# Table load, root order, key stacks and idle TensorE products in a fused two-block transformer kernel

### Which function is being tuned?

```python
x = x + attn_a(layernorm(x), w_attn, w_proj, adapter_wte, gating)   # 32 heads, rope, causal
x = x + ffn(layernorm(x), W_base, b_base, W_router, b_router, lora_A, lora_B)
x = x + attn_b(layernorm(x), Wqk_w, Wqk_b, Wv_w, Wv_b, Wo_w, Wo_b)  # 8 heads of 16
x = x + ffn(layernorm(x), W_base, b_base, W_router, b_router, lora_A, lora_B)

def layernorm(x, eps=1e-5):
    return (x - mean(x)) / sqrt(var(x) + eps)

def attn_b(x, ...):
    attn = softmax(q @ k.T) / sqrt(128)
    return (attn @ v) @ Wo_w.T + Wo_b

def ffn(x, ...):
    weights = sparsemax(x @ W_router.T + b_router)
    return x @ W_base.T + b_base + einsum(x @ lora_A, weights, lora_B)
```

### Which lines change?

- ScalarE takes one root of a constant at the start, before any data are there; the first root no longer loads the table.
- In the first norm ScalarE takes the root of tile t + 1 before it writes the scaled rows of tile t, not after.
- ident16, the bf16 identity, is written by GpSimd, not by VectorE (the counts of c_set move by one).
- ScalarE issues the transfers of the key stacks of heads 0 to 2 of group 0, after its last cast of the keys; SyncE issues those of the query stacks only.
- `pe_idle` multiplies ident16 by itself, 512 columns a product, into a bank whose content isn't read. It is called in the second attention (3, 4, 3 and 2 products) and in the own norm (3, 24, 4 and 8).

```diff
--- before.py
+++ after.py
@@ -180,7 +180,7 @@
         stats = norm("stats", [P, TT, 2, 6], F32)
         mv = norm("mv", [P, TT, 2], F32)
         rs = norm("rs", [P, 4, TT], F32)
-        eps = norm("eps", [P, 1], F32)
+        eps = norm("eps", [P, 2], F32)
 
 
 
@@ -568,8 +568,10 @@
             pool.affine_select(out=mask_max[:, HALF - P:HALF], in_=mask_max[:, HALF - P:HALF], compare_op=ALU.is_ge, fill=MASKED,
                                **row_minus_column).then_inc(c_set, 1)
             pool.wait_ge(c_set, 9)
+            pool.tensor_copy(ident16[:], ident[:]).then_inc(c_set, 1)
+            pool.wait_ge(c_set, 10)
             pool.memset(raw(kst[96:98, :, :]), 1.0).then_inc(c_set, 1)
-            pool.wait_ge(c_set, 10)
+            pool.wait_ge(c_set, 11)
             pool.memset(raw(vst[:, :, :, 2 * HD:VROW]), 1.0).then_inc(c_set, 1)
             for t in range(TT):
                 pool_first_scale(pool, t)
@@ -581,11 +583,12 @@
         def act_start(act):
 
             act.wait_ge(c_set, 6)
+            act.activation(eps[:, 1:2], eps[:, 0:1], ACT.Sqrt)
             act_first_root(act, 0)
             for t in range(TT):
-                act_first_scaled(act, t)
                 if t + 1 < TT:
                     act_first_root(act, t + 1)
+                act_first_scaled(act, t)
                 if t:
                     act_first_norm_hi(act, t - 1)
                 if t in FIRST_WEIGHTS_AT:
@@ -598,7 +601,6 @@
         def dve_start(dve):
 
             dve.wait_ge(c_set, 9)
-            dve.tensor_copy(ident16[:], ident[:])
             for t in range(TT + 3):
                 if t < TT:
                     dve.wait_ge(x_ld[t // 2], 16)
@@ -609,6 +611,12 @@
                     dve_first_inverse(dve, t)
             dve.wait_ge(at_hi, 1)
             dve.tensor_tensor(at[:, :, 32:32 + AK], at_raw[:], raw(at[:, :, 0:AK]), ALU.subtract).then_inc(at_lo, 1)
+
+        def pe_idle(pe, bank, count):
+
+            for _ in range(count):
+                pe.matmul(bank, ident16[:], ident16[:].unsqueeze(1).broadcast_to([P, HALF // P, P]), start=True, stop=True,
+                          skip_group_check=True)
 
         def pe_start(pe):
 
@@ -1400,9 +1408,8 @@
         def sp_a(sp):
 
             sp_a_weights(sp, 1, 0)
-            for part in range(2):
-                for h in range(3):
-                    sp_stack(sp, 0, h, first=True, parts=(part,))
+            for h in range(3):
+                sp_stack(sp, 0, h, first=True, parts=(0,))
             for p in (1, 2):
                 sp_a_weights(sp, 1, p)
             sp_max_rows(sp, 0, 0)
@@ -1431,7 +1438,7 @@
                     mm = pe.matmul(o, a, x, start=start, stop=stop)
                 mm.then_inc(SA.proj_done, 1)
             pe.wait_ge(at_lo, 1)
-            pe.wait_ge(c_set, 11)
+            pe.wait_ge(c_set, 12)
             early = pe_job(pe, 1, Q0)
             for v in range(HA.lead):
                 pe_max(pe, 0, v, first=True)
@@ -1462,6 +1469,8 @@
             act_first_hi(act, 0, 1)
             act_first_copy(act, 1, 1)
             act_first_hi(act, 1, 1)
+            for h in range(3):
+                sp_stack(act, 0, h, first=True, parts=(1,))
             act.wait_ge(SA.proj_done, 3)
             for half in range(2):
                 cols = slice(half * HALF, (half + 1) * HALF)
@@ -2372,12 +2381,15 @@
                 pe_b_project(pe, p, (1,)).then_inc(b_proj, 1)
             phase_begin(pe)
             pe_b_project(pe, V_, (0, 1)).then_inc(b_proj, 1)
+            pe.wait_ge(b_src_lo, 1)
+            pe_idle(pe, banks[:, 6, :], 3)
             pe_b_scores(pe, 0)
             pe.wait_ge(b_v_f, 1)
             for t in range(TT):
                 mm = pe.transpose(proj_bank(V_)[:, t * P:(t + 1) * P], v_f[:, t * P:(t + 1) * P], ident[:])
             mm.then_inc(b_v_t, 1)
             pe_b_scores(pe, 1)
+            pe_idle(pe, banks[:, 6, :], 4)
             for u in range(UNITS):
                 if u + 2 < UNITS:
                     pe_b_scores(pe, u + 2)
@@ -2392,10 +2404,12 @@
                 if u and u % OT == 0:
                     pe_b_values(pe, u // OT - 1)
             pe_b_values(pe, NHB - 1)
+            pe_idle(pe, banks[:, 7, :], 3)
             pe.wait_ge(b_ysum, NHB // 2)
             for t in range(OT):
                 mm = pe.transpose(y_by_row[:, t * P:(t + 1) * P], y_t[:, t * P:(t + 1) * P], ident[:])
             mm.then_inc(b_yt, 1)
+            pe_idle(pe, banks[:, 7, :], 2)
             pe.wait_ge(b_y, 2)
             for t in range(OT):
                 mm = pe.transpose(y_turned[:, t * P:(t + 1) * P],
@@ -2445,8 +2460,11 @@
                         mm = pe.matmul(out_bank(t, o), yt_own[x][:, t * P:(t + 1) * P], wo[a][:, o * HALF:(o + 1) * HALF],
                                        start=m == 0, stop=m == 2)
                 mm.then_inc(o_mm, 1)
-            for t in range(OT + 2):
-                pe_norm_step(pe, OWN_NORM, t, alone=True)
+            pe_idle(pe, banks[:, 7, :], 24)
+            pe_norm_step(pe, OWN_NORM, 2, alone=True)
+            pe_idle(pe, banks[:, 7, :], 4)
+            pe_norm_step(pe, OWN_NORM, 3, alone=True)
+            pe_idle(pe, banks[:, 1, :], 8)
             pe_logits(pe, 1, xo, OWN, 0, (0,))
             pe_lora_h(pe, 1, xo, OWN, 0, (0,))
             pe_turn_logits(pe, 1, OT, banks[:, 1, :])
```

### What does the profiler show before the change?

The page is one execution under the profiler, slowest core; times in us unless marked ns, Lnnn a source line. Parts: engine busy times, 40 slices in busy tenths (PEclk is TensorE's granted clock), DMA queues, the critical chain, the costliest instruction groups (busy, mean ns, idle before and its releaser), DMA issues.

```text
span 1065.5 us, 15101 instructions; the slowest of 8 cores (1055.4 to 1065.5 us)
## 1 busy us (share of the span) xinstructions
PE 985.8 (93%) x4824; PEld 766.2 (72%) x4824; DVE 735.3 (69%) x1722; ACT 569.0 (53%) x1173; POOL 464.8 (44%) x581
## 2 busy tenths in 40 slices
PE   2998999999999999999999877999999999999768
PEld 2766777777777777777777554678876888877646
DVE  5667878878878878878788778625774247628651
ACT  4525777777777777777767756652112011227610
POOL 5333646746647647548467557632240000015210
PEclk9999999999999999999999977999999999998969
DMA  7051233432333442432443554028002021135001
GB/s 237 26 144 37 61 90 97 110 90 73 111 97 86 115 99 74 100 98 82 109 97 97 138 142 136 11 95 300 18 1 79 1 99 74 45 74 159 1 1 40
DMA packets 39357, 94.45 MB, mean 89 GB/s; under 512 B 13390, under 2 KB 14446, under 8 KB 39278
## 3 DMA queue, kind: packets, MB, share of 16 engines
q1 hardware_dynamic: 38222, 92.35, 31.2%
q0 software_dynamic: 1056, 1.13, 0.4%
HBM read 47.09 MB, written 10.44 MB: 54 GB/s over the span
## 4 chain that ended last, share of the span: by engine, by line
PE 74%; DVE 10%; DMA 4%; SPq 4%; issue 3%; ACT 3%; POOL 1%; ACTq 0%; DVEq 0%; POOLq 0%
PE banks L954 19%; PE banks L2110 11%; PE banks L835 10%; PE banks L688 6%; PE banks L785 5%; PE banks L1560 4%; SPq L753 2%; PE banks L2352 2%; PE banks L2458 2%; DMA d_col<-y_out 2%; PE banks L2426 2%; PE banks L981 1%; PE banks L2052 1%; PE banks L519 1%; DMA qst<-m_row_lo 1%
## 5 line engine op out<-in xcount | busy, mean ns | idle before, releaser
L795 ACT ACTIVATE banks<-banks 128x512 f32<-128x512 f32 (+3 forms) x384 | 184.5, 481 | 127.6 <-PE banks L785 125.7
L811 DVE TENSOR_TENSOR prob<-banks,prob 128x512 fp32r<-128x512 f32 (+3 forms) x384 | 210.7, 549 | 17.7 <-ACT prob L804 17.3
L771 POOL TENSOR_SCALAR_AFFINE_SELECT prob<-prob 128x256 fp32r<-128x256 f32 x256 | 112.1, 439 | 228.5 <-DVE prob L811 227.3
L835 PE MATMUL banks<-prob,vst 128*66 128x512 f32 (+3 forms) x768 | 203.3, 347 | 8.1 <-ACT y_out L850 7.6
L804 ACT CAST prob<-banks 128x512 fp32r<-128x512 f32 (+3 forms) x384 | 185.1, 482 | 8.6
L954 PE MATMUL banks<-xt_hi,w_keys_values 128*128 128x512 f32 x448 | 157.3, 399 | 0.0
L785 PE MATMUL banks<-qst,kst 98*128 98x512 f32 (+3 forms) x384 | 138.5, 361 | 15.0 <-DMA qst<-m_row_lo 9.1
L688 PE MATMUL banks<-kst,qst 96*128 96x512 f32 (+3 forms) x384 | 138.5, 362 | 6.0 <-DVE m_row_lo L709 3.5
L835 PEld LDWEIGHTS banks<-prob,vst 128*66 128x66 f32 x768 | 99.9, 139 | 58.4 <-issue 17.7
L785 PEld LDWEIGHTS banks<-qst,kst 98*128 98x128 f32 x384 | 73.6, 192 | 44.6 <-DVE prob L811 13.7
L736 DVE TENSOR_REDUCE m_part<-banks 128x1 f32<-128x512 f32 x112 | 76.9, 687 | 39.9 <-PE banks L688 39.4
(11 more groups left out here) (309 smaller groups left out, 2004.2 us busy)
## 6 DMA issues: line engine op xcount, KB each, us to landing
wq_raw<-w_qkv_dram SPq DMA_DIRECT2D x24, 512.0 KB, 3.8
X<-x_in_dram SPq DMA_DIRECT2D x8, 1024.0 KB, 9.8
qst<-srcq_hi SPq DMA_DIRECT2D x64, 128.0 KB, 2.3
kst<-srck_hi SPq DMA_DIRECT2D x64, 128.0 KB, 2.4
w_raw<-w_base_dram SPq DMA_DIRECT2D x12, 512.0 KB, 6.0
qst<-srcq_lo SPq DMA_DIRECT2D x32, 128.0 KB, 2.4
kst<-srck_lo SPq DMA_DIRECT2D x32, 128.0 KB, 2.4
y<-y_out SPq DMA_DIRECT2D x64, 64.0 KB, 2.0
```

The lines of the kernel that those rows point to most:

```text
L771: pool.affine_select(out=corner, in_=corner, compare_op=ALU.is_ge, fill=0.0, base=0, pattern=[[0, 2], [1, P]], channel_multiplier=-1).then ...
L795: act.activation(scores, scores, ACT.Exp, scale=SCALE_A).then_inc(SA.exp_done, 1)
L811: dve.tensor_tensor(prob[:, 1, u % HA.ring, 0:q1 - q0], main_bank(u)[:, 0:q1 - q0], raw(prob[:, 0, u % HA.ring, 0:q1 - q0]), ALU.subtract) ...
L835: mm = pe.matmul(y_bank_a[:, q0 - half * HALF:q1 - half * HALF], vst[:, kt, value_slot(g, j), :], prob[:, s, u % HA.ring, 0:q1 - q0], star ...
```

### How long did it take before?

| what | value |
|---|---|
| median of 3 runs | 1064.36 us (1063.6 to 1167.27) |
| the profiled execution | 1067.22 us |
| its span on the slowest core | 1065.5 us (all cores: 1055.4 to 1065.5) |
| mean granted TensorE clock, slowest core | 0.971 (all cores: 0.971 to 0.979) |
| PE busy | 985.8 us (93%) |
| DVE, ACT, POOL busy | 735.3, 569.0, 464.8 us |
| share of the chain that ended last | PE 74%, DVE 10%, DMA 4%, SPq 4%, ACT 3% |

### Did it help?

New time over old: 0.9951, so close to no change.

The changed kernel took 1057.7 us (median of 8 runs) against 1063.66 us for the kernel before, on the same chip: a ratio of 0.9951, with a 95% interval of 0.9938 to 0.9965. By the ratio that is 5.2 us less, 3.7 to 6.6 us by the interval; the two medians lie 6.0 us apart. Ratios compare fast executions alone: in a slow one, such as the changed kernel's of 1141.45 us, the cores of one die ran at a lower granted clock.

What follows compares the result with a forecast made beforehand. Pace was set by first-norm latency, then weights landing, then half-clock TensorE in the second block's attention and own norm. Gains of 0.5, 0.2, 2.5 and 3.3 us sum to 6.5 us, giving 1058 us, range 1052 to 1063 us.

Steps and rivals of the forecast that it cites:

- four terms: Start 0.5 us, key stacks 0.2 us, second block's attention 2.5 us, own norm 3.3 us; sum 6.5 us.
- The own norm, predicted 3.3 us: Own norm kept at full clock: one tile's transposes save 0.9 us, 5 us of logits and LoRA products about 2.4 us.
- the wait of 6.28 us: Own norm: TensorE idled 6.28 us, and its transposes then took 1.97 us.
- its risk of 1069 us: Clock falls anyway, 24 idle products at some 0.43 us delay second tile's transposes 4 to 5 us, start gives nothing.
- The second block's attention, predicted 2.5 us: Second block's attention: some 8 us of half-clock TensorE work shrink by 3.5 us, of which VectorE's steps leave about 2.5 us.
- if the clock holds: Second block's attention: condition that added products filling gaps ahead of the fall keep TensorE's clock up, for about 2.5 us.
- The start, predicted 0.5 us: Start: table load of 1.28 us leaves the chain, earlier roots shorten first tiles about 1 us each; most waits, 0.5 us counted.
- the bound: Start: the key weights' transfer doesn't come sooner, so most of the gain waits at ScalarE's cast of them.
- the row behind it: Start: ScalarE's key-weight cast, begun at 28.16 us after a 0.30 us gap read as waiting for their transfer.
- The key stacks, predicted 0.2 us: Key stacks: TensorE waited only 0.20 us for them; 0.2 us counted, which a later ScalarE copy of values may take back.

### Why was the prediction right, and which of its terms were off?

The prediction was 1058 us from 1064.36 us, 6.5 us less by four terms; measured were 1057.7 us and, by the ratio, 5.2 us less (3.7 to 6.6 us). That the two times lie so close is in part luck: in this comparison the kernel before took 1063.66 us, 0.7 us less than the prediction set out from, and the start gave more than predicted while the attention gave less. The main cause of the gain is TensorE's granted clock in the own norm: with that stage's idle products alone the kernel took 1061.66 us, 3.3 us less than the kernel before, and without them, the rest of the change in place, it was at 0.9995 of it.

- **The own norm, predicted 3.3 us: right.** The stage from the attention's output product to the last dense products went from 24.6 us to 21.5 us, 3.1 us less, by the median of the cores. The transposes take 1.1 us for 1.97 us, logits and LoRA products 5.05 us for 7.33 us, and the granted clock stays at 1.00 where it was at 0.50. The Trainium skill says in "TensorE: Matmul & The Clock Gate", Part 1, that the clock has a throttled default state of 1.2 GHz and that activity releases it to 2.4 GHz; the traces agree, with 0.50 and 1.00 as the levels, and 1.00 held once products filled the waits.
- **Which products do it was not seen.** The prediction named the wait of 6.28 us, and laid its risk of 1069 us to the 24 products that fill it; it didn't ask which of the idle products hold the clock. Without these 24 the kernel was at 0.9958 of the one before (the whole change 0.9951), with the logits at full clock; without the 4 and 8 that stand around the second tile's transposes it was at 0.9979, with the logits at half. Without the 24 the clock fell in the long wait but was back before the second tile's transposes on five of eight cores; on the other three these transposes ran at half clock, which cost 0.7 to 0.8 us. The risk didn't come about: with all of them in place the clock didn't fall, and the 24 ended 1.09 us before the first tile's data.
- **The second block's attention, predicted 2.5 us: mis-sized.** The step that failed is "if the clock holds": with the change it still fell, for 3 to 7 us on each core in place of 10 to 14 us. The attention went from 57.85 us to 56.16 us, 1.7 us less by the median of the cores and 1.0 us by the mean; over the profiled executions of four kernels with just these idle products there and three without, the means over all cores differ by 0.9 us (56.7 and 57.6 us). A wait of 1.31 us behind the filled gaps, for the low part of the first probabilities, was left open. With six more products there the clock didn't fall on any core, the attention took 54.88 us, 3.0 us less than before the change by the medians and 2.7 us by the means, and the kernel was at 0.9908 of the one before. So 2.5 us was about right for a clock that holds.
- **The start, predicted 0.5 us: the bound right, the row behind it misread, the size somewhat more, 1.0 us.** The third tile's scaled rows came 3 us sooner after the first statistics, and then ScalarE waited 1.0 to 2.0 us for the weights of the queries and 0.2 to 2.2 us for those of the keys, on every core. The prediction had only foreseen the second of these waits, and the row that it read for it doesn't show one: on the slowest core of the kernel before the key weights had landed at 27.81 us, ahead of the gap of 0.30 us, and ScalarE was busy with the cast before theirs until 28.25 us. The bound came true all the same, because the transfer came no sooner when ScalarE was ready for it sooner. With the changes at the start and of the key stacks alone the kernel was at 0.9988 (0.9973 to 1.0002). The Trainium skill puts a switch to another set of functions at about 1283 ns of table load and some 1380 ns of drain ("ScalarE: Activation LUTs", What ACT_TABLE_LOAD costs). The trace agrees on the load, 1.28 us, and shows no drain behind this first load of the kernel: it began at 10.10 us, and the root at 11.39 us.
- **The key stacks, predicted 0.2 us: nothing that could be seen.** Waits of 0.2 to 0.3 us for them stood on five of eight cores before and on none after; no run has this change alone, and the runs can't tell such a difference in the time.

What stays open is how much of the start's and the attention's gain reaches the time. In the kernel without the own norm's idle products the median of the cores gives 2.6 us for both, and their mean 1.9 us; its time was 0.5 us below the kernel before, 2.0 us at most by the interval. The time is that of the slowest core, and where its clock falls in the stages that weren't changed differs from run to run; that this hides the rest is argued, not shown. It also stays open why the kernel with six more products in the attention is 4.6 us faster than the changed kernel by the two ratios, when its attention is only 1.3 to 1.7 us shorter; it has four executions.

### What carries over to other kernels?

Idle products are worth placing right ahead of the matmuls that the end waits for, in the short waits of the stage that leads there: 12 such products gave 2.8 us, while 24 in a longer wait before them gave 0.7 to 0.8 us on three of eight cores, nothing on the other five, and nothing that the time could tell. After filling gaps, look for the wait that is still open: one of 1.31 us kept 1.3 us of the attention's gain back by the medians, 1.7 us by the means. And when a chain at the start is shortened, look at what lands next: 3 us gained on the first tiles became 1 us, since the weights came when they had come before.

### What was not expected of the hardware?

The clock fell to half after a stretch in which TensorE was far from idle: in the changed kernel's attention, on the slowest core, it was busy for 2.40 of the 4 us from 953 us, with waits of 0.29 and 1.31 us between its products, and ran at 0.50 from 957 to 963 us. In the own norm before the change, two rounds of transposes of 1.97 us each, with a wait of 1.70 us between them, didn't bring the clock back on the slowest core:

```profile
1024.67 1.97 PE L519 MATMUL banks<-ident,xn 128*128 128x128 f32 x8 [1.70 <-DVE xn L423]
```

With four idle products in that wait (1.75 us at half clock), and the long wait ahead left open, it was back for the second round, which took 1.09 us, on five of the eight cores.
